# Expert pieces in pairs, a full-width transpose of maxima, and both projections in one half step

### What does this kernel compute?

```python
x = x + tanh(g_xattn[0]) * xattn(layernorm(x), ctx, ctx, ...)     # softmax(q k / 4) v, then Wo
t = layernorm(x)
probs = softmax(t @ router_w.T + router_b)
top_p, top_i = top_k(probs, 2); w = top_p / (sum(top_p) + EPS)
y_all = einsum('nh,ehd->ned', t, expert_weights)                  # all 8 experts
x = x + tanh(g_ffn[0]) * sum_k w_k * y_all[n, top_i[k]]           # and two factors near 1
x = x + tanh(g_xattn[1]) * xattn(layernorm(x), ctx, ctx, ...)
x = x + tanh(g_ffn[1]) * bitlinear(gelu(bitlinear(layernorm(x), w1)), w2)
```

### Which lines change?

Expert pieces go two at a time into the even half steps from 18 to 32 instead of one into each of 17 to 32. The tile `mp`, which held the maxima and their rounding rests in 32 columns, becomes 128 columns wide, with the others set to zero once by GpSimd, and the transpose writes 128 rows, of which 32 are read as before. The two halves of a query projection in half steps 16 and 18 (for pass 1, a key projection) both stand in 16.

```diff
-    pair(1, 16, "SPLIT", "K", 3, step=2)
+    pair(1, 16, "SPLIT", "K", 3, step=0)
...
                 pair(p, 15, "XT", step=0)
-                pair(p, 16, "SPLIT", "Q", B + p - 2, step=2)
+                pair(p, 16, "SPLIT", "Q", B + p - 2, step=0)
             put(p, 16, ("R3", ()))
             put(p, 17, ("R4", ()))
             for k in range(NT * NE // 2):
-                put(p, 17 + k, ("ME", (b, k // (NE // 2), k % (NE // 2))))
+                put(p, 18 + k // 2 * 2, ("ME", (b, k // (NE // 2), k % (NE // 2))))
...
-        mp = sb("mp", [P, 2, MP * GH * NT])
+        mp = sb("mp", [P, 2, P])
...
-        POOL_ID, POOL_KS, POOL_HALFS, POOL_VG, POOL_ALL = 2, 3, 6, 7, 10
+        POOL_ID, POOL_KS, POOL_HALFS, POOL_VG, POOL_ALL = 2, 3, 6, 7, 11
...
+                g.memset(mp[:, :, MP * GH * NT:P], 0.0).then_inc(c_pool, 1)
...
-                nc.tensor.transpose(o[0:MP * GH * NT, 0:P], mp[:, i % 2, :], identf[:]).then_inc(pe_mt, 1)
+                if due(c_pool, POOL_ALL):
+                    pe.wait_ge(c_pool, POOL_ALL)
+                nc.tensor.transpose(o[:, 0:P], mp[:, i % 2, :], identf[:]).then_inc(pe_mt, 1)
```

### What does the profiler show before the change?

How to read it: one execution, slowest core, us unless ns; L and a number is a source line. 1 busy time by engine, 2 the same in 40 slices (tenths; PEclk the granted TensorE clock), 3 DMA queues, 4 the chain that set the end, 5 groups by cost and what they waited for, 6 DMA issues and landing times.

```text
span 732.4 us, 10199 instructions
## 1 busy us (share of the span) xinstructions
PE 680.7 (93%) x3638; PEld 331.9 (45%) x3638; DVE 550.7 (75%) x1201; ACT 418.7 (57%) x538; POOL 163.2 (22%) x243
## 2 busy tenths in 40 slices
PE   4899999999999999999999999999999999998878
PEld 2433433444545545454554454543443444443345
DVE  2787987877888678887788878878497859994175
ACT  2247766844345734557345564376777576766756
POOL 6115233531012220122201221024220311130032
PEclk9999999989999999999999999999999999999999
DMA  7957689224210142203403133041622162200001
GB/s 233 261 165 284 197 264 267 60 44 131 44 44 30 45 131 44 44 31 88 112 19 74 35 94 90 8 111 58 158 59 61 44 130 52 53 2 17 1 8 51
DMA packets 39026, 66.74 MB, mean 91 GB/s; under 512 B 5184, under 2 KB 13888, under 8 KB 38720
## 3 DMA queue, kind: packets, MB, share of 16 engines
q1 hardware_dynamic: 38128, 65.57, 32.2%
q10 hardware_dynamic: 848, 0.53, 0.2%
HBM read 38.29 MB, written 27.26 MB: 90 GB/s over the span
## 4 chain that ended last, share of the span: by engine, by line
PE 70%; DVE 17%; ACT 8%; issue 4%; DMA 1%; POOL 0%; SPq 0%; DVEq 0%; ACTq 0%
PE psO L844 13%; PE psS L816 11%; PE psX L767 8%; PE psT L830 7%; DVE mx L1299 7%; PE psX L905 5%; PE psX L881 4%; PE psX L906 4%; PE psX L907 4%; ACT pt L1085 3%; PE psX L787 3%; PE psX L957 2%; PE psX L861 2%; PE psX L800 2%; DVE xs L1446 2%
## 5 line engine op out<-in xcount | busy, mean ns | idle before, releaser
L1085 ACT ACTIVATE pt<-psT 128x1024 f32<-128x1024 f32 x256 | 262.1, 1024 | 209.3 <-PE psT L830 206.8
L1299 DVE TENSOR_REDUCE mx<-psS 128x1 f32<-128x512 f32 x512 | 325.7, 680 | 51.7 <-PE psS L816 51.4
L816 PE MATMUL psS<-ks,qs 48*128 48x512 f32 x512 | 141.6, 500 | 1.9 <-DVE mx L1299 1.8
L844 PE MATMUL psO<-pt,vg 128*32 128x512 f32 x1024 | 139.4, 617 | 0.1
L830 PE MATMUL psT<-qs,ks 50*128 50x512 f32 x512 | 114.1, 415 | 6.1 <-ACT pt L1085 5.0
L816 PEld LDWEIGHTS psS<-ks,qs 48*128 48x128 f32 x512 | 55.8, 184 | 130.5 <-issue 73.2
L1446 DVE SCALAR_TENSOR_TENSOR xs<-psX,coef,xs 128x256 f32<-128x256 f32 x128 | 61.8, 483 | 35.5 <-PE psX L907 32.2
L617 POOL TENSOR_TENSOR parts<-qf,parts 128x512 fp32r<-128x512 f32 x30 | 38.4, 1280 | 121.8 <-ACT parts L1029 121.8
L830 PEld LDWEIGHTS psT<-qs,ks 50*128 50x128 f32 x512 | 51.8, 187 | 22.4 <-ACT pt L1085 19.3
L636 POOL TENSOR_SCALAR lnw<-mv 128x4 f32<-128x4 f32 x14 | 3.2, 228 | 259.4 <-DVE mv L1189 259.4
L905 PE MATMUL psX<-moeh,xh 128*128 128x512 f32 x128 | 57.1, 446 | 1.7 <-DVE xs L1446 1.7
(11 more groups left out here) (139 smaller groups left out, 784.4 us busy)
## 6 DMA issues: line engine op xcount, KB each, us to landing
ks<-kd SPq DMA_DIRECT2D x64, 192.0 KB, 4.0
qs<-qd SPq DMA_DIRECT2D x64, 192.0 KB, 4.7
kd<-parts SPq DMA_DIRECT2D x16, 512.0 KB, 2.9
qd<-parts SPq DMA_DIRECT2D x16, 512.0 KB, 2.7
kd<-parts SPq DMA_DIRECT2D x16, 256.0 KB, 3.5
qd<-parts SPq DMA_DIRECT2D x16, 256.0 KB, 3.4
ctxb<-in_ctxT SPq DMA_DIRECT2D x7, 512.0 KB, 4.1
xs<-in_x SPq DMA_DIRECT2D x4, 512.0 KB, 6.4
```

Source lines behind the costliest of these rows:

```text
L816: mm(psS[:, i % 3, :], qs[at:at + KR, 2 * g + a, k * P:(k + 1) * P], ks[at:at + KR, 2 * g + a, :], start=True, stop=True).then_inc(pe_s, 1)
L844: i = mm(psO[32 * j:32 * j + 32, :], vg[:, p % 2, k, g * GH + j, :], pt[:, s % RING, j, :], start=k == 0, stop=k == NT - 1, tile_position= ...
L1085: a(pt[:, G % RING, 2 * half:2 * half + 2, :], psT[:], ACT.Exp, scale=SCALE).then_inc(a_exp, 1)
L1299: v.tensor_reduce(mx[:, w // GH % 2, r, col:col + 1], psS[:, i % 3, :], AX.X, ALU.max).then_inc(v_max, 1)
```

### How fast was the old version?

| | before |
|---|---|
| time, median of 3 runs | 731.21 us (728.81 to 731.76) |
| span of the profiled execution | 732.4 us |
| TensorE matmul (PE) busy | 680.7 us, 93% |
| VectorE (DVE) busy | 550.7 us, 75% |
| ScalarE (ACT) busy | 418.7 us, 57% |
| GpSimd (POOL) busy | 163.2 us, 22% |
| chain that ended last, by engine | PE 70%, DVE 17%, ACT 8%, issue 4%, DMA 1% |

### Faster or slower?

New time over old: 1.0079, so slower.

| | before | after |
|---|---|---|
| time, median | 731.41 us (728.81 to 734.01, 10 runs) | 736.82 us (733.86 to 742.16, 10 runs) |
| span of the profiled execution | 732.4 us | 734.9 us |
| TensorE (PE) busy | 680.7 us | 673.8 us |
| VectorE (DVE) busy | 550.7 us | 552.8 us |

The ratio is 1.0079, with a 95% interval of 1.0056 to 1.0102: the change costs 5.4 us.

The account below looks back on a forecast made before the run. TensorE, 93% busy, was taken to set the pace in the expert stage. Waits of 2.2 us per pass, 9 in four, against gains of 4 (pairs) and 3 (transpose): 731 + 9 - 4 - 3 = 733; predicted 732.5 us, between 724 and 739.

Parts of the forecast that it names:

- what the maxima transpose waits for: Expert stage: maxima transposes come sooner after the second piece's eviction and wait perhaps 0.2 us, twice a pass.
- What pairs save: Expert pieces: a second behind the first saves 0.1 us, perhaps again at the end; 3 to 6 us for 32 pairs.
- The wide transpose: Maxima transpose, 32 times: hands over to its full-width neighbours with 0.1 us less delay each, a gain of 3 us.
- Bank waits behind output transposes: Even steps transposing outputs: the second expert piece waits 0.8 us for its bank, until VectorE's maxima and normalisation are done.
- The projections: Step 18: both query projections stand ahead of the score matmuls VectorE needs before the routing chain, costing 1 us more.
- its slow end: Bank waits also hold up the maxima behind them; each of some 60 half steps loses 0.1 us more, ending at 739 us.

### Why the measured time lay in the range and the reasons were wrong

The prediction was 732.5 us, no change, with slower by over 0.5% at 0.30 and a range up to 739 us. Measured were 736.82 us: inside the range, but a loss of 0.8%, 5.4 us, where no change was held likeliest. Its terms:

- **The step that failed: what the maxima transpose waits for.** It was said to come sooner after the second piece's eviction and to wait perhaps 0.2 us, twice a pass. In half step 20 of passes 2 to 4 it waited 1.44 us, and half steps 19 and 20 together took 6.95 us in passes 2 and 4 against 6.0 before. The prediction followed TensorE and VectorE and left out GpSimd, which is busy 22% of the time. But GpSimd's bias addition, 2.36 us long, starts once the expert pieces ahead of half step 20 are emptied. Pairing left two such pieces in place of three, all done in half step 18; so the addition moved from 2.1 us after VectorE's copy of the maxima to 1.1 us ahead of it, and the copy took 1.24 us in place of 0.17. **This collision is the main cause of the loss**: with the addition put two half steps later and all else kept, the kernel took 731.27 us, as before the change (ratio 1.0, 0.998 to 1.0021), in place of 736.82. With the pairs alone, neither of the other parts in, the same copy took 1.24 us again, and the kernel 732.98 us.
- **More came back than the waits hold.** Moving the addition brought 5.5 us, and the waits alone are 3 x 1.06 = 3.2 us. The mean granted clock of the timed executions was 0.9869 with the change and 0.9902 with the addition moved, worth an estimated 2 us by how time and clock go together from one execution of a kernel to the next. The two kernels with the collision had the lowest mean clocks, 0.9869 and 0.9877 (the pairs alone), the others 0.9897 and more. That the waits bring the lower clock fits this and isn't shown: of the three profiled waits after the change, only the one in pass 3 was followed, 1.1 us later, by a stretch at half clock.
- **What pairs save.** 3 to 6 us were forecast from the 0.1 us that a second piece saves behind the first. Half steps 21 to 32 took 33.78 us in place of 34.36 in pass 4, and 0.54 to 0.58 us less in each of four passes, 2.2 us in all: right in kind and below the low end. Half steps 25 and 26, which transpose outputs, are in this number and lost 0.29 us each pass (6.29 against 6.00).
- **The wide transpose.** 3 us of gain were forecast, from a hand-over shorter by 0.1 us each time; no row stood behind that 0.1. None came. In pass 0, where it is the only thing changed, the 32 half steps took 81.85 us after and 81.79 before (from the first transposed scores of pass 0 to those of pass 1). Before the change a piece began 0.5 us after the transpose ahead of it (290.03 and 289.54 us); most of that was a wait for its bank, as with the pairs it fell to 0.06 us behind the wide transpose and to 0.03 us behind the narrow one.
- **Bank waits behind output transposes.** 0.8 us were forecast. The second piece of half step 18 waited 1.13 us for the normalisation, in half step 26 0.15 us: the mechanism is there, and it is large in half step 18, where VectorE also has the routing chain (each token's choice of two experts) to finish. Putting the first two pieces into half steps 17 and 18 again took 0.69 us a pass away and, with the addition moved too, brought 728.43 us, below the kernel before (ratio 0.9962, 0.9943 to 0.9982).
- **The projections.** A cost of 1 us a pass was forecast for having both ahead of the routing chain, from a wait of 0.81 us before a projection in half step 18. That wait was for VectorE to empty an expert piece, and the change moves the projection away from it, into half step 16. Alone they gave 730.99 us, ratio 0.9989 (0.9966 to 1.0012): no loss. Beside the pairs there is one of 0.32 us a pass: half steps 15 to 18 took 15.17 us in the whole change and 14.85 with the pairs alone, where a projection still stood between the output transpose and the pair.

The forecast gain of 3 us from the transpose, which did not come, and the forecast cost of 4 us from the projections, of which 1.3 came, nearly cancelled in the sum; the main part of the measured loss came from a cost that the sum did not hold. So it is in part luck that the time lay in the range: its slow end was reasoned from maxima held up by 0.1 us in some 60 half steps, and half steps 21 to 32 became shorter instead.

An estimate of the whole from the traces: the collision cost 2.9 us (three times 0.95) and half steps 15 to 18 some 2.8 (four times 0.69: 15.17 us against 14.48 where no piece waits for the normalisation), and the other pairs saved 2.2. That is 3.5 us of the 5.4. With the addition moved the last two nearly cancel, and the time is that of the kernel before. For the pairs alone the same sum gives some 2 us, and 1.6 were measured. What the whole change lost beyond its sum, some 2 us, may have come with its lower clock; but the pairs alone had a lower clock too and lost no more than their sum, so this stays open.

### What carries over to other kernels?

When work is moved in a table that all engines walk, list for each engine what its waits are counted from: an instruction that nobody moved starts earlier if fewer pieces now stand ahead of it. Then look at what it overlaps in its new place, above all small VectorE copies on the critical path beside long GpSimd operations. If a busy bar in the trace is several times longer than the same operation elsewhere, look for the instruction of another engine that ends with it, and move that one by a step before undoing the change.

### What did the runs show of the hardware that was not expected?

A VectorE copy of 16 columns took 1.24 us beside a GpSimd addition and 0.17 us alone, and ended 0.03 us after it. The maxima over scores in PSUM were not stretched by the same addition: 1.28 us for two, at 439.11 us as elsewhere. The wait doesn't appear as idle time of VectorE but inside the copy's own duration.

The kernel before already shows it at other places. This line of its trace gives the copies' shortest, median and longest duration in ns:

```profile
L1311 DVE CAST mp<-mx x32: 174/175/900, 38.0 to 668.7; 128x16 fp32r<-128x16 f32 x32
```

Of these 32 copies 13 took 0.40 to 0.90 us, and each of the 13 ended about 0.03 us after a GpSimd instruction that had begun before it. So such collisions could be seen before the change. What is new after it is that the longer addition meets the copies of passes 2 to 4.

The Trainium skill, in "SBUF — State Buffer", section "Who interferes with whom", says that a VectorE copy or cast in a two-port mode and a GpSimd operation take an exclusive lock on a shared port pair, that whichever starts first holds it for its whole instruction, and that reductions on this chip don't contend. The trace agrees on who waits, on how long and on the reductions: the addition had started 1.14 us earlier, the copy was held to its end, and the maxima ran on. That a port is what they share, and in which mode the copy ran, no run here shows.
